# A linear-attention block with a ternary FFN on eight cores: sums of weights on VectorE, fewer chunks at once, one more pair, and a new order at the head of the FFN

## The chip, the cores and the metric

The kernel runs on the eight cores of one Trainium2 chip, each with TensorE (PE), VectorE (DVE), ScalarE (ACT), GpSimd (POOL) and SyncE (SP, here the queue that issues the DMAs). The cores don't talk to each other. The metric is the device time of the slowest core in microseconds.

## The reference

For 4096 tokens of 512 numbers, in float32:

```
x   = layernorm(x + attention(x));  x = layernorm(x + ffn(x))
attention: xn = rms_norm(x); q, k, v = silu(xn Wq'), silu(xn Wk'), silu(xn Wv'); g = sigmoid(xn Wg')
           o_i = sum over j <= i of (q_i . k_j) v_j          (causal, linear: no softmax)
           returns (o * g) Wp'
ffn:       W -> clip(round(W / s), -1, 1) * s with s = mean|W|, for W_up, W_gate, W_down
           returns (silu(x W_up') * (x W_gate')) W_down'     (2048 hidden)
```

Because attention is linear, the tokens ahead of a core's own 512 enter only through the state, the sum of k_j v_j'.

## The kernel before

**Tiling.** Each core owns 512 tokens and gets the 3584 tokens (PREFIX = 28 chunks of 128) that may stand ahead of them, zeros where there are none. It computes k and v of all 28 chunks, adds k'v into four PSUM banks (state), then does its own tokens, the gate, the output projection, a layer norm and the FFN. A float32 product is made of three passes of fp32r matmuls: every operand is split into a high part (a copy, on ScalarE) and a low part (a subtraction, on VectorE), and high x high, high x low and low x high are added up (`passes`, L511).

**Three kinds of chunks.** Chunks 0 to 3 (FIRST = 4) are done *at once* while the weights arrive: for each of four quarters of Wv and Wk `early` (L531) multiplies all four chunks, v into the banks work[0..3], k into state[0..3]. Chunks 4 and 5 are done *alone* (`project`, L539: 12 matmuls each for k and v). Chunks 6 to 27 are done in *pairs* q = 1..11 (`pair`, L591) by a scheme of seven half-size products instead of eight (P1, P2, P6, P7, P5, P3, P4, six matmuls each), which needs sums of x (S1 to S4, `combine_x`) and sums of weights (T1 to T4, `combine_weights`). The four quarters of a pair are called K_A, V_B, V_A, K_B. `add_to_state(c)` (L579) is 12 matmuls for each chunk c.

**Norms.** rms_norm is a factor for each token. For chunks at once and alone it goes into the scale of silu (`function_of`, L925: silu from the bank with that scale, then a copy that is the high part; `low_part`, L1253, is VectorE's low part). For pairs x itself is scaled: `square_x(q)` (ScalarE, L992) squares the rows of two chunks, `norms_of(q)` (GpSimd, L1641) makes factors, `spread_norms(q)` (PE, L564) spreads them over partitions by two small matmuls, `scale_x(q)` (VectorE, L1271) multiplies, `combine_x(q)` adds up, and `split_x`, `split_combined` (ScalarE) and `low_x`, `low_combined` (VectorE) split. `square_x(q)` reads `rows`, which has two slots: the third load, rows(2), waits until the first slot's rows were squared (`load_rows`, L420).

**Order.** Every engine runs one list in the order written; nothing is reordered, and semaphores carry the waits. SP's list (L450 to L507) loads quarters of x and weights, rows and x of pairs, and pieces of FFN weights. ScalarE's loop over pairs (L1063) has, for each q: copy of P1 (`keep`), silu and high part of K_A, `square_x(q + 2)`, `split_x(q + 1)`, copy of P6, `split_combined(q + 1)`, copy of P5, sums of FFN pieces (`sum_piece`), V_B, V_A. PE needs the copy of P6 before it adds S1 to the same bank.

**Head of the FFN.** After the output projection four tiles of 128 tokens pass residual and statistics (VectorE), variance to factor (GpSimd), y (ScalarE, `norm_y`), four PE transposes, a high part (ScalarE, `high_y`), a low part (VectorE, `low_y`) and a copy (ScalarE, `copy_y`). Two hidden tiles are done whole (`expand`, `contract_whole`), 14 in seven pairs by the same seven products (`ffn_first` to `ffn_sixth`), for which `combine_y` makes sums of y, split by `high_y_t` and `low_y_t`. At the end the last tile of out is stored in two parts, both by SP.

## Time and profile before

| what | us |
|---|---|
| timed runs: median (lowest to highest of 3) | 393.64 (393.56 to 393.9) |
| profiled execution, its own time | 393.11 |
| its span on the slowest core, core 1 (all cores) | 391.4 (390.4 to 391.4) |
| PE busy / VectorE / ScalarE / GpSimd, on core 1 | 383.6 / 279.4 / 236.6 / 111.1 |

The span runs from the first to the last instruction of a core; the time has some 1.7 us more around it. PE's matmuls are pipelined: a row of n matmuls shows the time from the first start to the last end, and the price of one is the distance between starts. "Idle before" in brackets names what ended an engine's wait.

### The profile page before, as it was taken

The page shows a single profiled execution, that of the slowest core. Times are in us where ns is not written, and L with a number is a line of the kernel's source. Part 1 is how long each engine was busy: PE and PEld are TensorE (multiplying, and loading weights), DVE is VectorE, ACT ScalarE, POOL GpSimd, SP SyncE. Part 2 cuts the span into 40 slices and gives each one's busy share as a digit, 9 for nine tenths or more (in the row PEclk, how much of TensorE's full clock was granted, in tenths as well). Part 3 has the DMA queues.
Part 4 walks back from the last instruction along what each step waited for, and adds up shares of the span by engine and source line. Part 5 has one row for each costly group of instructions (what it writes and reads, how often), then busy time and mean ns, then how long its engine had stood idle before and what let it go on. Part 6 is the DMA issues. An engine that isn't in the chain of part 4 may idle for free.

```text
span 391.4 us, 5648 instructions; the slowest of 8 cores (390.4 to 391.4 us)
## 1 busy us (share of the span) xinstructions
PE 383.6 (98%) x2070; PEld 314.0 (80%) x2070; DVE 279.4 (71%) x390; ACT 236.6 (60%) x407; POOL 111.1 (28%) x125
## 2 busy tenths in 40 slices
PE   8999999999999999999999999999999999999994
PEld 7888888888888888888888888888887868878543
DVE  3547994769889876789875669986856585666654
ACT  5579588787778688767668637354311666566300
POOL 1078922304414303054001000000795219400011
PEclk9999999999999999999999999999999999999998
DMA  7999622701766416033171751440000000000001
GB/s 194 300 260 322 214 90 76 261 5 54 216 163 212 162 69 201 2 107 123 40 224 44 186 192 55 161 161 2 0 0 2 2 1 3 2 0 2 2 38 70
DMA packets 12411, 41.25 MB, mean 105 GB/s; under 512 B 1376, under 2 KB 1632, under 8 KB 12256
## 3 DMA queue, kind: packets, MB, share of 16 engines
q1 hardware_dynamic: 12384, 40.90, 33.2%
q8 instruction: 16, 0.26, 0.3%
q14 instruction: 11, 0.09, 0.1%
HBM read 39.85 MB, written 1.05 MB: 104 GB/s over the span
## 4 chain that ended last, share of the span: by engine, by line
PE 93%; DVE 2%; issue 1%; ACT 1%; DMA 1%; POOL 0%; POOLq 0%; SPq 0%
PE work L514 45%; PE state L514 24%; PE state L796 9%; PE work L766 4%; PE work L534 3%; PE state L534 3%; PE work L796 2%; DMA raw_vk<-w_vk 1%; PE state L759 1%; PE work L732 1%; DVE stats L1600 1%; DVE y L1597 1%; PE work L575 0%; POOL rstd L1717 0%; DVE y L1612 0%
## 5 line engine op out<-in xcount | busy, mean ns | idle before, releaser
L514 PE MATMUL state<-kv_parts 128*128 128x512 f32 x336 | 83.1, 391 | 0.0
L514 PEld LDWEIGHTS state<-kv_parts 128*128 128x128 f32 x336 | 62.4, 188 | 12.6
L1262 DVE TENSOR_TENSOR kv_parts<-t,kv_parts 128x512 fp32r<-128x512 f32 x56 | 44.8, 804 | 22.5 <-ACT kv_parts L979 17.4
L972 ACT ACTIVATE t<-t,rest 128x512 f32<-128x512 f32 x33 | 23.8, 720 | 22.4 <-DVE t L1321 22.4
L514 PE MATMUL work<-w_t,x_odd 128*128 128x512 f32 x144 | 35.6, 389 | 0.0
L1637 POOL TENSOR_SCALAR ssq<-ssq 128x2 f32<-128x2 f32 (+1 forms) x13 | 6.9, 528 | 100.7 <-ACT rows L997 86.6
L514 PE MATMUL work<-w_kv,x_even 128*128 128x512 f32 x138 | 33.5, 390 | 0.0
L514 PEld LDWEIGHTS work<-w_t,x_odd 128*128 128x128 f32 x144 | 27.0, 188 | 5.6
L514 PEld LDWEIGHTS work<-w_kv,x_even 128*128 128x128 f32 x138 | 25.8, 188 | 5.3
L514 PE MATMUL work<-w_t,x_even 128*128 128x512 f32 x120 | 29.6, 389 | 0.0
L979 ACT ACTIVATE kv_parts<-t 128x512 fp32r<-128x512 f32 x44 | 27.7, 630 | 1.1
L1692 POOL TENSOR_TENSOR s_codes<-codes 128x512 fp8e4<-128x512 fp8e4 x7 | 8.1, 1161 | 70.5 <-DVE sT L1262 57.0
L766 PE MATMUL work<-codes,hT 128*128 128x512 fp8e4 (+1 forms) x128 | 27.1, 366 | 0.7 <-DVE hT L1529 0.7
L514 PE MATMUL work<-w_kv,x_odd 128*128 128x512 f32 x108 | 26.6, 390 | 0.0
L514 PEld LDWEIGHTS work<-w_t,x_even 128*128 128x128 f32 x120 | 22.5, 188 | 4.7
L1321 DVE TENSOR_TENSOR t<-work,of_p_p 128x512 f32<-128x512 f32 x22 | 15.1, 687 | 12.3 <-ACT of_p_p L990 12.3
L514 PEld LDWEIGHTS work<-w_kv,x_odd 128*128 128x128 f32 x108 | 20.2, 188 | 4.4 <-DVE x_odd L1301 0.3
L766 PEld LDWEIGHTS work<-codes,hT 128*128 128x128 f16 x128 | 12.5, 98 | 13.0 <-DVE hT L1529 1.0
L796 PE MATMUL state<-y_t,s_codes 128*128 128x256 f16 x168 | 21.6, 273 | 0.0
L1183 ACT ACTIVATE of_f<-state 128x512 f32<-128x512 f32 x21 | 12.5, 595 | 14.7 <-PE state L796 14.6
L990 ACT ACTIVATE of_p_p<-work 128x512 f32<-128x512 f32 x22 | 12.9, 588 | 13.6 <-PE work L514 13.6
L997 ACT ACTIVATE rows<-rows 128x512 f32<-128x512 f32 x28 | 17.3, 617 | 2.7 <-DMA rows<-x_rows 2.7
(195 smaller groups left out, 797.1 us busy)
## 6 DMA issues: line engine op xcount, KB each, us to landing
rows<-x_rows SPq DMA_DIRECT2D x14, 512.0 KB, 6.7
x_raw<-x_pairs SPq DMA_DIRECT2D x12, 512.0 KB, 7.5
stage_r<-w_ffn SPq DMA_DIRECT2D x10, 512.0 KB, 7.7
stage_e<-w_ffn SPq DMA_DIRECT2D x8, 512.0 KB, 5.8
stage_s<-w_ffn SPq DMA_DIRECT2D x8, 512.0 KB, 6.1
late<-w_late SPq DMA_DIRECT2D x6, 512.0 KB, 6.0
stage_c<-w_ffn SPq DMA_DIRECT2D x6, 512.0 KB, 4.2
raw_vk<-w_vk SPq DMA_DIRECT2D x8, 256.0 KB, 7.1
```

The lines of the kernel that those rows point to most:

```text
L514: mm = pe.matmul(dst, lhs(a), rhs(b), start=start and n == 0, stop=stop and n == 2, skip_group_check=True)
L534: mm = pe.matmul(bank((kind, t))[:], x_early[:, a, k, t * P:(t + 1) * P], w_kv[:, n, b, k, :], start=k == 0 and (a, b) == PARTS[0], stop=k ...
L766: mm = pe.matmul(dst, hT[:, part, t, tt * P:(tt + 1) * P], codes[:, 2 * ET + t, cols], start=t == 0 and part == 0, stop=t == ET - 1 and pa ...
L796: mm = pe.matmul(dst[:, n * HALF:(n + 1) * HALF], block(WHOLE + 2 * s + n, k), other(part, k), start=start and first, stop=k == 1 and part ...
L972: act.activation(slot32(use), src, ACT.Silu, scale=rest[:, use[1]:use[1] + 1]).then_inc(quarter_silu, 1)
L979: act.activation(parts_of(use, 0), slot32(use), ACT.Copy).then_inc(hi_ready, 1)
L990: act.activation(dst[:], bank_y(q)[:], ACT.Copy).then_inc(snapshot_taken, 1)
L997: act.activation(src, src, ACT.Square, accum_out=ssq[:, c:c + 1]).then_inc(ssq_ready, 1)
L1183: act.activation(dst, ffn_banks(s)[0][:], ACT.Copy).then_inc(ffn_kept[name], 1)
L1262: dve.tensor_tensor(parts_of(use, 1), slot32(use)[:, 0:cols], parts_of(use, 0).bitcast(F32), ALU.subtract).then_inc(lo_ready, 1)
L1321: dve.tensor_tensor(slot32(use), src[:], kept[:], ALU.add).then_inc(quarter_added, 1)
L1692: pool.tensor_tensor(s1, a21, a22, ALU.add, saturate=False).then_inc(s_codes_ready, 1)
```

## The change

It moves the four sums of weights and the high parts of them from GpSimd to VectorE. Three chunks are done at once, one (chunk 3, loaded by a DMA of its own) alone, and chunks 4 to 27 in twelve pairs q = 0..11. The orders of the first stage on SP, ScalarE and VectorE are rewritten for that, the additions to the state stand behind the lone chunk, and in pair 0 the norms of pair 1 are spread behind product S3. Three FFN pieces are summed in later pairs. At the head of the FFN the last tile of y is made on VectorE from mean and factor; the sums of y are made in two halves of tokens of 128 columns; `contract_whole` stands later on PE. ScalarE issues the last store itself. The core of the diff:

```diff
 FIRST = 4
+AT_ONCE = 3
...
 
-EARLY = [("fv", t) for t in range(FIRST)] + [("fk", t) for t in range(FIRST)]
-PLAIN = [(kind, c) for c in range(FIRST, FIRST + 2) for kind in ("pk", "pv")]
+EARLY = [("fv", t) for t in range(AT_ONCE)] + [("fk", t) for t in range(AT_ONCE)]
...
 
-PAIRED = [use for q in range(1, PAIRS) for use in quarters(q)]
-SPLIT = ([("fv", 0), ("fv", 1)] + EARLY[FIRST:] + [("fv", 2), ("fv", 3)] + PLAIN + PAIRED
+PAIRED = [use for q in range(PAIRS) for use in quarters(q)]
+SPLIT = ([("fk", 0), ("fv", 0), ("fk", 1), ("fk", 2), ("fv", 1), ("fv", 2)] + PLAIN + PAIRED
...
-SUMS = {0: [0, 1, 2, 16], 1: [3, 4, 17], 2: [5, 6, 7], 3: [18], 4: [8, 9], 5: [10, 11], 6: [14, 15, 19], 7: [12, 13], 8: [20],
+SUMS = {0: [0, 1, 2], 1: [3, 4, 16], 2: [5, 6, 7], 3: [17], 4: [8, 9, 18], 5: [10, 11], 6: [14, 15, 19], 7: [12, 13], 8: [20],
...
         if use in PLAIN:
-            return work[PLAIN.index(use)]
+            return work[3] if kind == "pk" else work[0]
...
     def norm_bank(q):
-        return bank_y(q)
+        return bank_y(q) if q else work[1]
...
         for k in range(KT):
-            sp.dma_start(raw_first[:, k, :], x_first[k]).then_inc(first_loaded[k], 16)
+            sp.dma_start(raw_first[:, k, 0:AT_ONCE * P], x_first[k][:, 0:AT_ONCE * P]).then_inc(first_loaded[k], 16)
             for n in (V_, K_):
                 sp.dma_start(raw_vk[:, k, n, :], w_vk[k, n]).then_inc(vk_loaded[k][n], 16)
+        sp.dma_start(raw_first[:, :, AT_ONCE * P:FIRST * P],
+                     x_first.rearrange("k p t -> p k t")[:, :, AT_ONCE * P:FIRST * P]).then_inc(plain_loaded, 16)
         load_rows(0)
+        load_rows(1)
         load_x(0)
...
         sp.wait_ge(firstlo_ready, KT)
+        sp.wait_ge(plainlo_ready, 1)
         for n in range(RESIDENT, RESIDENT + 2):
             load_piece(n)
         load_rows(4)
-        load_x(2)
-        load_rows(5)
-        sp.wait_ge(bank_full, len(EARLY))
-        load_piece(STREAM)
         sp.wait_ge(traw_ready, 4)
         for n in range(RESIDENT + 2, RESIDENT + 4):
             load_piece(n)
+        sp.wait_ge(bank_full, len(EARLY) + len(PLAIN))
+        load_piece(STREAM)
         for q in range(PAIRS):
-            if 0 < q and q + 3 < PAIRS:
...
             if q == PAIRS - 2:
...
-            pe.wait_ge(bank_read, ORDER_ROWS["fv", PLAIN.index((kind, c))])
             for k in range(KT):
-                tile = k if c == FIRST else KT + (k + 2) % KT
-                block, first = tile // 2, tile % 2 * P
-                mm = passes(bank((kind, c))[:], lambda a: x_even[:, a, block, first:first + P],
+                mm = passes(bank((kind, c))[:], lambda a: x_early[:, a, k, c * P:(c + 1) * P],
                             lambda b: w_kv[:, n, b, k, :], k == 0, k == KT - 1)
...
-            pe.wait_ge(norm_ready, q)
+            pe.wait_ge(norm_ready, q + 1)
             pe.wait_ge(ident_ready, 1)
-            if q == 1:
-                pe.wait_ge(bank_read, ORDER_ROWS["pv", FIRST])
-            elif q == 2:
-                pe.wait_ge(bank_read, ORDER_ROWS["pv", FIRST + 1])
+            if q == 0:
+                pe.wait_ge(bank_read, ORDER_ROWS["fv", 1])
...
+            pe.wait_ge(x_scaled, q + 1)
+            if q == 0:
+                pe.wait_ge(bank_read, ORDER_ROWS["pk", AT_ONCE])
             multiply(q, bank_y(q), A11, k_rows(0))
-            if q == 1:
-                pe.wait_ge(bank_read, ORDER_ROWS["pk", FIRST])
+            if q == 0:
+                pe.wait_ge(bank_read, ORDER_ROWS["pv", AT_ONCE])
             else:
                 pe.wait_ge(quarter_added, added(q - 1, K_A))
             multiply(q, bank_x, A12, k_rows(2))
-            if q + 1 < PAIRS:
-                spread_norms(q + 1)
-            add_to_state(last_a)
+            if q:
+                if q + 1 < PAIRS:
+                    spread_norms(q + 1)
+                add_to_state(last_a)
             pe.wait_ge(xlo_ready, x_split(q))
             pe.wait_ge(snapshot_taken, snapshot(q, "P1"))
-            pe.wait_ge(tlo_ready, 2)
+            pe.wait_ge(tlo_ready, 1)
             multiply(q, bank_y(q), S2, of_t(T2), start=False)
-            if q == 1:
-                pe.wait_ge(bank_read, ORDER_ROWS["pk", FIRST + 1])
+            if q == 0:
+                pe.wait_ge(bank_read, ORDER_ROWS["fv", 2])
                 pe.wait_ge(tlo_ready, 3)
             else:
                 pe.wait_ge(quarter_added, added(q - 1, K_B))
             multiply(q, bank_z, S3, of_t(T3))
+            if q == 0:
+                spread_norms(1)
             add_to_state(last_b, range(1))
             pe.wait_ge(snapshot_taken, snapshot(q, "P6"))
...
-        a, b = chunks_of(0)
-        pe.wait_ge(xlo_ready, x_split(0))
-        project("pk", K_, a)
-        project("pv", V_, a)
+        pe.wait_ge(plainlo_ready, 1)
+        project("pk", K_, AT_ONCE)
+        pe.wait_ge(bank_read, ORDER_ROWS["fv", 0])
+        project("pv", V_, AT_ONCE)
         add_to_state(0)
-        project("pk", K_, b)
-        add_to_state(1)
-        spread_norms(1)
-        project("pv", V_, b)
-        add_to_state(2)
-        add_to_state(3)
-        for q in range(1, PAIRS):
+        spread_norms(0)
+        for c in range(1, AT_ONCE):
+            add_to_state(c)
+        for q in range(PAIRS):
...
         def transpose_y(tt):
-            pe.wait_ge(y_ready, tt + 1)
...
         ffn_first(0)
-        contract_whole(0)
         ffn_second(0)
         ffn_first(1)
+        contract_whole(0)
+        ffn_third(0)
         contract_whole(1)
-        ffn_third(0)
         for s in range(1, FFN_PAIRS + 1):
...
         for k in range(KT):
             split_early(k)
-        square_x(-2)
-        square_x(-1)
         split_plain()
-        for use in SPLIT[:2]:
+        for q in range(-2, 1):
+            square_x(q)
+        for use in EARLY_SPLIT:
             function_of(use)
-        square_x(0)
-        for use in SPLIT[2:2 + FIRST]:
-            function_of(use)
+        split_x(0)
+        split_combined(0)
         square_x(1)
-        for use in SPLIT[2 + FIRST:2 * FIRST]:
-            function_of(use)
-        function_of(PLAIN[0])
-        function_of(PLAIN[1])
-        sum_piece(SUMS[0][0])
-        function_of(PLAIN[2])
-        square_x(2)
-        split_x(1)
-        function_of(PLAIN[3])
-        split_combined(1)
-        for t in SUMS[0][1:]:
-            sum_piece(t)
-
-        for q in range(1, PAIRS):
-            if q > 1:
+
+        for q in range(PAIRS):
+            if q:
                 silu_of(q - 1, K_B)
...
 
-        for tt in range(TT):
+        for tt in range(TT - 1):
             norm_y(tt)
             high_y(tt)
-            if tt == TT - 1:
-                copy_y(2)
-            elif tt:
+            if tt:
                 copy_y(tt - 1)
+        copy_y(TT - 2)
+        high_y(TT - 1)
         copy_y(TT - 1)
...
 
         silu_whole(0)
+        high_y_t(0)
         silu_whole(1)
...
         ffn_keep(0, "P1")
-        high_y_t(0)
+        high_whole(0)
+        high_y_t(1)
         high_whole(1)
-        high_y_t(1)
...
+        act.wait_ge(last_half_ready, 1)
+        act.dma_start(out[TT - 1][:, LAST_PARTS[1]], last).then_inc(last_stored, 16)
...
+
+            (b11, b12), (b21, b22) = ([raw_vk[:, 2 * half:2 * half + 2, which, :] for which in (K_, V_)] for half in range(2))
+            t1, t2, t3, t4 = (t_raw[:, n] for n in range(4))
+            if first:
+                dve.tensor_tensor(t1, b12, b11, ALU.subtract).then_inc(traw_ready, 1)
+                return
+            dve.tensor_tensor(t3, b22, b12, ALU.subtract).then_inc(traw_ready, 1)
+            dve.wait_ge(traw_ready, 1)
+            dve.tensor_tensor(t2, b22, t1, ALU.subtract).then_inc(traw_ready, 1)
+            dve.wait_ge(traw_ready, 3)
+            dve.tensor_tensor(t4, b21, t2, ALU.subtract).then_inc(traw_ready, 1)
 
         def scale_x(q):
...
-        def low_t(n):
+        def split_t(n, order):
+
             dve.wait_ge(traw_ready, 4)
...
-        for k in range(KT):
+        for k in range(2):
+            low_early(k)
+        combine_weights(True)
+        for k in range(2, KT):
             low_early(k)
         low_plain()
-        for use in SPLIT[:2 * FIRST]:
+        combine_weights(False)
+        for order, n in enumerate((T2, T3, T1)):
+            split_t(n, order + 1)
+        for use in EARLY_SPLIT[:5]:
             low_part(use)
-        low_part(PLAIN[0])
-        low_part(PLAIN[1])
-        for n in range(2):
-            low_t(n)
-        scale_x(1)
-        combine_x(1)
-        low_part(PLAIN[2])
-        low_x(1)
-        low_t(2)
-        low_combined(1)
-        low_part(PLAIN[3])
-        low_t(3)
-
-        for q in range(1, PAIRS):
-            if q > 1:
+        scale_x(0)
+        combine_x(0)
+        low_part(EARLY_SPLIT[5])
+        low_x(0)
+        low_part(EARLY_SPLIT[6])
+        low_combined(0)
...
+        last = TT - 1
+        for tt in range(last):
             add_residual(tt)
         low_y(0)
-        add_residual(3)
+        add_residual(last)
+        dve.wait_ge(mean_ready, TT)
+        dve.tensor_scalar(ln[:, last, 1:2], ln[:, last, 1:2], LN_EPS, None, ALU.add).then_inc(last_var_ready, 1)
         low_y(1)
+        dve.wait_ge(rstd_ready, TT)
+        dve.tensor_scalar(y32[:, last, :], u32[:, last, :], ln[:, last, 0:1], rstd[:, last:TT], ALU.subtract,
+                          ALU.mult).then_inc(last_y_ready, 1)
         low_y(2)
-        low_y(3)
-
-        def combine_y(n):
-
-            dve.wait_ge(y_copied, TT)
-            dve.wait_ge(oglo_ready, KT)
-            (b11, b12), (b21, b22) = ([y_columns[:, 2 * half:2 * half + 2, t * HALF:(t + 1) * HALF] for t in range(2)] for half in range(2))
...
+            if first:
+                dve.wait_ge(y_copied, TT - 1 + half)
+                dve.wait_ge(oglo_ready, KT)
                 dve.tensor_tensor(t1, b12, b11, ALU.subtract).then_inc(y_combined, 1)
                 dve.tensor_tensor(t3, b22, b12, ALU.subtract).then_inc(y_combined, 1)
-            elif n == 1:
-                dve.wait_ge(y_combined, 1)
+            else:
+                dve.wait_ge(y_combined, 4 * half + 1)
                 dve.tensor_tensor(t2, b22, t1, ALU.subtract).then_inc(y_combined, 1)
-            else:
-                dve.wait_ge(y_combined, 3)
+                dve.wait_ge(y_combined, 4 * half + 3)
                 dve.tensor_tensor(t4, b21, t2, ALU.subtract).then_inc(y_combined, 1)
+
+        combine_y(0, True)
+        low_y(last)
+        combine_y(0, False)
+        combine_y(1, True)
+        combine_y(1, False)
...
-        combine_y(0)
         dve.wait_ge(scales_ready, 3)
         hidden_whole(0)
-        combine_y(1)
+        low_y_t(0)
         low_whole(0)
         hidden_whole(1)
-        low_y_t(0)
-        combine_y(2)
+        low_y_t(1)
         low_whole(1)
...
+        pool.tensor_tensor(rstd[:, TT - 1:TT], ln[:, TT - 1, 1:2], minus_half[:, 0:1], ALU.pow).then_inc(rstd_ready, 1)
         pool.wait_ge(y_tlo_ready, 2)
```

## Rows read from the trace of the kernel before

**Rows 1.** The page: the chain that ended last, shares of the span by engine.

```profile
PE 93%; DVE 2%; issue 1%; ACT 1%; DMA 1%; POOL 0%; POOLq 0%; SPq 0%
```

**Rows 2.** Windows of core 1: stretch, busy us (count), PEclk, DMA share, GB/s.

```profile
50.09:204.00 153.91, 153.91 (x689) 127.58 (x689) 123.55 (x179) 116.88 (x209) 39.08 (x48) 1.00 0.39 124
300.00:322.60 22.60, 21.27 (x217) 17.22 (x216) 16.19 (x26) 13.41 (x21) 5.25 (x13) 1.00 0.01 1
388.00:391.40 3.40, 0.00 (x0) 0.00 (x0) 0.48 (x1) 0.40 (x1) 0.26 (x1) 0.65 0.23 77
```

**Rows 3.** Chain of waits, first 30 us: start us, us, what.

```profile
5.74 3.45 PE work L534 x12
9.19 2.72 PE state L534 x12
...
28.23 1.81 PE work L514 x8
```

**Rows 4.** Timeline of VectorE near 15 us: start us, us, instruction, count.

```profile
15.13 1.52 DVE L1234 TENSOR_TENSOR w_kv<-raw_vk,w_kv 128x512 fp32r<-128x512 f32 x2
```

**Rows 5.** Line L424 between 17 and 20 us, core 1, then core 4.

```profile
L424 SPq DMA_DIRECT2D rows<-x_rows x1: 327/327/327, 17.9 to 17.9; - x1
...
DMA to landing us min/median/max: 6.5/6.5/6.5
...
L424 SPq DMA_DIRECT2D rows<-x_rows x1: 328/328/328, 17.9 to 17.9; - x1
...
DMA to landing us min/median/max: 3.9/3.9/3.9
```

**Rows 6.** Timeline of the engines, 52 to 59 us, ahead of pair 2.

```profile
52.96 0.33 PE L575 MATMUL work<-ident_r,norm 128*128 128x128 f32 x2
...
53.13 2.96 PE L514 MATMUL state<-kv_parts 128*128 128x512 f32 x12
...
54.63 1.21 DVE L1277 TENSOR_TENSOR x_raw<-x_raw,work 128x1024 f32<-128x1024 f32 x1
...
57.33 0.83 ACT L1015 ACTIVATE x_even<-x_raw 128x768 fp32r<-128x768 f32 x1
57.42 0.68 DVE L1262 TENSOR_TENSOR kv_parts<-t,kv_parts 128x512 fp32r<-128x512 f32 x1
...
58.06 0.58 ACT L990 ACTIVATE of_p<-work 128x512 f32<-128x512 f32 x1
```

**Rows 7.** VectorE's groups by line and form: busy us, mean ns, idle before.

```profile
L1343 DVE TENSOR_SCALAR below<-stage_r,nthr 128x1024 f16<-128x1024 f32 x8 | 6.0, 748 | 0.1
...
L1268 DVE TENSOR_TENSOR x_even<-x_raw,x_even 128x1024 fp32r<-128x1024 f32 x1 | 1.2, 1226 | 5.7 <-ACT x_even L1001 5.7
```

**Rows 8.** Timeline of ScalarE, 16.5 to 28 us.

```profile
20.00 0.63 ACT L997 ACTIVATE rows<-rows 128x512 f32<-128x512 f32 x1 [2.12 <-DMA rows<-x_rows]
...
21.25 1.04 ACT L1001 ACTIVATE x_even<-x_raw 128x1024 fp32r<-128x1024 f32 x1
24.19 0.69 ACT L947 ACTIVATE t<-work,rms 128x512 f32<-128x512 f32 x1 [1.90 <-PE work L534]
...
25.45 0.67 ACT L947 ACTIVATE t<-work,rms 128x512 f32<-128x512 f32 x1
```

**Rows 9.** Timeline of the engines, 300 to 323 us, the FFN's head.

```profile
310.18 0.66 PE L732 MATMUL work<-ident,y 128*128 128x128 f32 x4 [0.53 <-ACT y L1126]
...
316.26 1.05 ACT L1141 ACTIVATE y_t<-y_t_raw 128x1024 f16<-128x1024 f32 x1
...
316.44 1.47 PE L766 MATMUL work<-codes,hT 128*128 128x512 fp8e4 x6 [0.70 <-DVE hT L1529]
...
317.34 1.22 DVE L1516 SCALAR_TENSOR_TENSOR y_t<-y_t_raw,y_t 128x1024 f16<-128x1024 f32 x1
```

**Rows 10.** Line L506, the last two stores: durations, starts, landing.

```profile
L506 SPq DMA_DIRECT2D out<-y x2: 332/380/429, 388.8 to 389.2; - x2
...
DMA to landing us min/median/max: 1.8/1.9/1.9
```

144 lines of the change are left out of this document (69 added, 75 removed).

## The prediction

> **What bounds the kernel now.** I read the page first. TensorE (PE) is in 93% of the chain that ended last, so a change counts only where it moves PE's stream [rows 1]. Then the windows: PE is busy through all of the first 153.9 us of the pairs, while the 22.6 us around the head of the FFN hold 1.3 us without a matmul [rows 2]. So I price two things: how many matmuls PE issues, and where PE will wait that it doesn't now. The chain of the first 30 us gives the price of a matmul: twelve with 512 columns advance PE by 2.72 us, 0.227 us each; only the first twelve take 3.45, 0.73 more, and from 9.19 us PE never waits [rows 3]. So the first stage is bound by PE and not by the arrival of weights.
>
> The profiled execution took 393.11 us (span 391.4 and 1.7 around it); the three timed runs have a median of 393.64, 0.53 above. I work out a difference on the profiled core 1 and add it to the median.
>
> **Matmuls saved.** Before: four chunks at once (4 x 24 matmuls) and two alone (2 x 24), 144. After: 3 x 24, 1 x 24, and one pair of seven products of six, 42: 138. Six fewer at 0.227 are -1.36 us. The twelfth pair needs one more spreading of norms, which costs PE 0.17 us (from 52.96 to 53.13, when the next matmul starts) [rows 6]. Additions to the state stay 28 x 12. Weights: with three chunks PE spends 18 x 0.227 = 4.1 us on each quarter of them, so its fourth begins near 5.74 + 0.73 + 3 x 4.1 = 18.7 us, and VectorE has split the last weights by 16.65 now [rows 4]. Even with the new sum T1 (1.23 us) put in between, 0.8 us is left. Cost nothing; if that cover went, up to 1.2 us.
>
> **Sums of weights on VectorE.** Four sums of 128x1024 at 1.23 us [rows 7], and for each a copy and a subtraction. A copy of this size from and to SBUF isn't in the trace; the nearest row, a one-source operation of 128x1024, took 0.75, the two-source one 1.23 [rows 7]: I take 0.75 and keep 1.23 as the other end. The low half of the lone chunk ends near 17.0, the three sums left end near 20.6, three splits of 1.9 near 26.3 (27.7 by the other end). TensorE first needs something behind them, the low parts of the first v, near 30. GpSimd's four sums and four copies go, but nobody on the chain waited for them. So the move is worth nothing either way.
>
> **Wait 1, the lone chunk's v: +2.2 us.** In the new order of ScalarE the squares of chunks 4 and 5 (square_x(0)) stand ahead of *all* functions of the first banks; before, two functions came first. These squares need rows(2), whose load can be issued only when the squares of rows(0) are done, near 17.9 us. In the trace it lands 6.5 us later on core 1, at 24.4, and 3.9 us later, at 21.8, on core 4: the latest and the earliest of the eight, of which four land after 23.6 and four before 22.5 [rows 5]. Nothing ahead of it in the queue gets smaller by then: the 64 KB cut from each of four loads come back as one load of 256 KB. From the landing: two squares 1.25 us (20.00 to 21.25), then the function of k of chunk 0 with its high part 1.26 (24.19 to 25.45), then silu of v of chunk 0, 0.67, which frees bank work[0] [rows 8]. Sum 3.2 with the signal: 27.65 us. PE meanwhile does 72 + 12 matmuls: 5.74 + 0.73 + 84 x 0.227 = 25.5, and then waits for this bank, since the v of the lone chunk goes to work[0]: 27.65 - 25.5 = 2.2 us. With the landing of core 4 it is 25.05, and no wait. Behind the waiting project stand all additions to the state, so PE has nothing else. Bounds 0 and 2.8 (the 512-byte rows of the lone chunk's load might push rows(0) by half a microsecond). I take core 1, because the slowest core is the time, and because with this wait it would be the slowest after, too.
>
> **Wait 2, the third chunk's sum: +1.0 us.** VectorE takes the low part of v of chunk 2 only after scale_x(0) and combine_x(0), and these start when PE has spread the norms, just before add_to_state(1). From spread to low part, by the rows of the next pair: spreading 0.33 and signal 0.05, scale to the end of the fourth sum 2.79 (54.63 to 57.42), low part 0.68: 3.9 us [rows 6]. PE has 0.17 + 12 x 0.227 = 2.9 us of work in between. It waits 1.0 (0.8 to 1.2), on every core.
>
> **Wait 3, in pair 0: +2.2 us.** spread_norms(1) stands behind product S3, and only three matmuls (0.68 us) behind it PE needs the copy of P6. On ScalarE that copy stands behind split_x(1), which needs scale_x(1) on VectorE, which needs the spread norms. Spread 0.33, signal 0.05, scale 1.21, split 0.73 till the copy starts, copy 0.58, signals 0.1: 3.0 us [rows 6]. PE's cover is 0.17 + 0.68 = 0.85. It waits 2.2 (2.0 to 2.4). In the other pairs 12 + 12 more matmuls lie between, 5.4 us, which is why the trace of before shows no such wait there. Later consumers in pair 0 (copy P5, V_B, the low half of T4) come 1 us or more before PE needs them.
>
> Rest of the first stages: sums of pieces 16, 17 and 18 move to a later pair; ScalarE has up to three pieces in a pair now too. Nothing.
>
> **Head of the FFN: -1.1 us.** PE waits 0.53 for the last y and 0.70 for the low half of the first hidden tile [rows 9]. With y of the last tile made on VectorE straight from mean and factor, ScalarE's queue and GpSimd's shift leave that chain, some 1.9 us: the first wait goes. The low half of the last yT is late next, by 0.15. The second wait goes because contract_whole(0) moves behind two products; next is the first half of the sums of y, whose high and low halves (1.05 and 1.22 us) now have to be there for P6: by my chain 316.1 against PE at 315.8, a wait of 0.3. With the pitch of transposes unchanged this leaves 1.23 + 0.3 - 0.45 = 1.1 (0.4 to 1.5).
>
> **Last store: -0.3 us.** Two stores leave SP's queue at 388.8 and 389.2 and land 1.9 and 1.8 us later [rows 10]. Issued by ScalarE the second starts beside the first: the end moves from 391.0 to 390.7. Bounds -0.4 and +0.3 (no DMA of ScalarE's queue is in the trace).
>
> **Sum.** -1.36 + 0.17 + 2.2 + 1.0 + 2.2 - 1.1 - 0.3 = +2.8 us: 395.9 by the profiled execution, 396.4 by the median.
>
> **A rule against the change.** PE's granted clock was 1.00 across the 0.5 and 0.7 us waits near the FFN, and 0.65 in the last 3.4 us, when no matmul ran [rows 2]. So it falls in some idleness, and waits 1 and 3 are longer than any wait inside the kernel now. The Trainium skill (TensorE: Matmul & The Clock Gate, section "Why this matters for your kernels") says that a gap in the middle of a kernel brings the clock down to its lower level and costs throughput behind it. By that rule the forecast would be too low; the third rival below is worked out from rows alone. No row shows an idle time between 0.7 and 3.4 us, so the trace speaks for neither.
>
> **Rivals.**
> 1. Rows(2) lands on every core as it did on core 4. Then wait 1 is 0, and the rest of the sum stands: 394.2. For it: on half of the cores it lands before 22.5. Against: one late core is enough. It decides at a landing of 25.5 - 3.2 = 22.3 us.
> 2. Not slower, by cover: waits 2 and 3 have one source, the way from the spread norms through scale_x to ScalarE and VectorE. Were that way covered (PE reaching the spread with scaled x not needed so soon, as in pairs 1 to 11), both go: 393.2, and without wait 1 391.0. It decides where the way takes less than 0.85 us, and by the rows it takes 3.0; so this needs an order of instructions that I misread.
> 3. The clock falls in wait 1 or 3. Matmuls at half of 2.4 GHz cost twice: an estimate from the start, where the first twelve took 0.73 more, is 0.73 us for a fall [rows 3]; with one or two, 397.1 to 397.9, say 397.5.
> 4. Three chunks are too little cover for the weights, and PE waits up to 1.2 us there: 397.6. Against: the slack of 2 us at the fourth quarter, 0.8 with T1 [rows 4].
>
> **Chances.** Forecast 0.62 (its own range 395.2 to 397.3), rivals 0.17, 0.10, 0.08 and 0.03. The time is that of the forecast, 396.4. A measurement tells 0.2% (0.8 us) from no change. Faster: 0.07 of rival 2 and 0.01 of rival 1. Same: 0.11 of rival 1, 0.03 of rival 2. Slower: the rest, 0.78. The range takes in rival 1 near its middle and both rivals above: 393.9 to 397.7.
>
> **What would show it.** In the trace of after: PE's wait for ScalarE ahead of the lone chunk's v ending some 3.2 us after rows(2) landed (wait 1); PE idle 1.0 us ahead of add_to_state(2), released by VectorE (wait 2); PE idle 2.2 us ahead of S1 of pair 0, released by ScalarE's copy, with split_x(1) right in front of it (wait 3); no wait over 0.2 us near the transposes; two last stores issued within 0.1 us. I am wrong if PE has no wait over 0.5 us between 20 and 55 us, or if P1 of pair 1 starts before 51 us on core 1.

## The result, and the profile after

The changed kernel takes 399.25 us (median of 397.42 to 400.03) against 393.77 before (the three runs known at the time of the forecast had 393.64): a ratio of 1.0133, interval 1.0106 to 1.0159. That is slower and clear of noise, as forecast, but 2.9 us above the 396.4 predicted and 1.55 above the upper end of the range. The profiled execution took 398.8 us with spans of 392.7 to 396.9 us on the eight cores, where before they were 390.4 to 391.4. So the change has also pulled the cores apart, and the slowest, core 7, is read here. In most runs of experiments 1 to 5, of the first kernel of 6 and of 7 some cores ran slower than the others throughout, whatever the kernel, so there traces and spans of the other cores, called undisturbed below, are compared and not times.

The page of after, its first line and the chain by engine, answers to [rows 1]:

```profile
span 396.9 us, 5668 instructions; the slowest of 8 cores (392.7 to 396.9 us)
...
PE 86%; DMA 4%; DVE 3%; issue 2%; SPq 2%; ACT 2%; POOL 0%; POOLq 0%; DVEq 0%
```

PE's share of the chain has fallen from 93% to 86%, and transfers hold 4%: other engines and the DMAs now set PE's pace somewhere. The timeline of PE on core 7 says where (start us, us, instruction, count, idle before):

```profile
7.96 2.27 PE L539 MATMUL state<-w_kv,x_early 128*128 128x512 f32 x9
10.66 2.35 PE L539 MATMUL work<-w_kv,x_early 128*128 128x512 f32 x9 [0.43 <-ACT w_kv L914]
...
23.07 2.88 PE L519 MATMUL work<-w_kv,x_early 128*128 128x512 f32 x12
28.35 4.58 PE L519 MATMUL work<-w_kv,x_early 128*128 128x512 f32 x12 [2.40 <-ACT t L952]
32.73 2.98 PE L519 MATMUL state<-kv_parts 128*128 128x512 f32 x12
35.54 0.33 PE L577 MATMUL work<-ident_r,norm 128*128 128x128 f32 x2
35.72 2.96 PE L519 MATMUL state<-kv_parts 128*128 128x512 f32 x12
39.46 3.06 PE L519 MATMUL state<-kv_parts 128*128 128x512 f32 x12 [0.78 <-DVE kv_parts L1254]
...
47.80 0.33 PE L577 MATMUL work<-ident_r,norm 128*128 128x128 f32 x2
47.97 0.91 PE L519 MATMUL state<-kv_parts 128*128 128x512 f32 x3
50.87 1.65 PE L519 MATMUL work<-w_t,x_even 128*128 128x512 f32 x6 [1.99 <-ACT of_p L993]
52.36 2.20 PE L519 MATMUL state<-kv_parts 128*128 128x512 f32 x9
...
57.12 2.88 PE L519 MATMUL work<-w_kv,x_odd 128*128 128x512 f32 x12
```

All three waits of the forecast stand in brackets: ahead of the lone chunk's v (28.35), of the third chunk's sum (39.46) and of S1 of pair 0 (50.87). What PE loses in each is a little more than the bracket, since the idle time is counted from a modelled end: start to start, less 0.227 for a matmul, it is 2.56, 0.95 and 2.16 us. Waits below are given in this way. Beside the first wait stands a row that the sum did not have: the twelve matmuls at 28.35 take 4.38 us to the next row, where twelve take 2.72. The timeline of the other engines shows what the three waits waited for:

```profile
25.15 0.63 ACT L1000 ACTIVATE rows<-rows 128x512 f32<-128x512 f32 x1 [4.63 <-DMA rows<-x_rows]
...
26.39 0.67 ACT L952 ACTIVATE t<-state,rms 128x512 f32<-128x512 f32 x1
27.63 0.67 ACT L952 ACTIVATE t<-work,rms 128x512 f32<-128x512 f32 x1
...
38.72 0.69 DVE L1254 TENSOR_TENSOR kv_parts<-t,kv_parts 128x512 fp32r<-128x512 f32 x1
...
48.24 1.22 DVE L1282 TENSOR_TENSOR x_raw<-x_raw,work 128x1024 f32<-128x1024 f32 x1 [2.21 <-PE work L577]
49.49 0.84 ACT L1017 ACTIVATE x_odd<-x_raw 128x768 fp32r<-128x768 f32 x1 [0.75 <-DVE x_raw L1282]
50.24 0.58 ACT L993 ACTIVATE of_p<-work 128x512 f32<-128x512 f32 x1
```

ScalarE waits 4.63 us for rows(2), squares, makes k's silu and then v's (27.63 + 0.67), and PE starts at 28.35, 3.2 us behind the landing, on which the squares start (25.15). Ahead of S1 the chain is the predicted one: scale 48.24, split_x(1) 49.49, copy 50.24, PE 50.87.

Windows of core 7, then of core 4, then of core 5 (columns as in [rows 2]: busy us of PE, PEld, DVE, ACT and POOL, PEclk, DMA share, GB/s):

```profile
28.30:30.00 1.70, 1.65 (x6) 1.37 (x7) 0.84 (x2) 1.64 (x3) 1.36 (x2) 0.84 0.79 234
30.00:32.00 2.00, 2.00 (x6) 1.52 (x6) 1.22 (x2) 1.97 (x4) 0.00 (x0) 0.50 1.01 354
32.00:34.00 2.00, 2.00 (x9) 1.60 (x8) 0.86 (x2) 1.94 (x5) 0.00 (x0) 0.78 1.08 336
...
306.87:329.47 22.60, 22.47 (x230) 18.44 (x229) 17.11 (x32) 13.62 (x22) 7.34 (x13) 1.00 0.00 1
...
50.00:52.00 2.00, 2.00 (x7) 1.57 (x6) 0.40 (x1) 1.03 (x2) 0.00 (x0) 0.55 0.43 121
...
50.00:52.00 2.00, 2.00 (x10) 1.68 (x9) 1.41 (x2) 2.00 (x4) 0.00 (x0) 1.00 0.52 137
```

The first three rows name the cause of the slow matmuls: behind the 2.56 us wait, when PE had done some five matmuls again, the granted clock fell from 1.00 to 0.50, its lower level (1.2 of 2.4 GHz), and eight matmuls ran at that speed before it rose. On core 4 the same happened behind wait 3 (0.55 at 50 to 52 us), on core 5 it didn't (1.00), though both waited 2.17 us. The fourth row answers to the window of [rows 2] around the head of the FFN, 6.87 us later: 0.13 us without a matmul instead of 1.33.

### The profile page after: what moved, and what is told of

The parts are those of the page before. It is cut to its first block, busy times and chain, and to the rows that moved or that the text cites. A ratio compares the mean times of both kernels' runs of the same rounds, so it can differ in the third digit from the quotient of the medians.

```text
span 396.9 us, 5668 instructions; the slowest of 8 cores (392.7 to 396.9 us)
## 1 busy us (share of the span) xinstructions
PE 384.6 (97%) x2066; PEld 313.2 (79%) x2066; DVE 285.7 (72%) x414; ACT 238.5 (60%) x411; POOL 94.8 (24%) x118
## 4 chain that ended last, share of the span: by engine, by line
PE 86%; DMA 4%; DVE 3%; issue 2%; SPq 2%; ACT 2%; POOL 0%; POOLq 0%; DVEq 0%
PE work L519 46%; PE state L519 23%; PE state L800 9%; PE work L770 4%; DMA rows<-x_rows 4%; PE work L800 2%; PE state L763 1%; SPq L457 1%; DVE x_raw L1282 1%; PE work L736 1%; ACT rows L1000 1%; DVE stats L1616 1%; DVE y L1613 1%; PE work L577 1%; SPq L455 0%
## 5 line engine op out<-in xcount | busy, mean ns | idle before, releaser
L1254 DVE TENSOR_TENSOR kv_parts<-t,kv_parts 128x512 fp32r<-128x512 f32 x56 | 38.6, 688 | 24.0 <-ACT kv_parts L982 20.5
L975 ACT ACTIVATE t<-t,rest 128x512 f32<-128x512 f32 x36 | 25.9, 719 | 23.8 <-DVE t L1326 23.7
L519 PE MATMUL work<-w_t,x_even 128*128 128x512 f32 x144 | 35.7, 390 | 2.0 <-ACT of_p L993 2.0
L519 PEld LDWEIGHTS work<-w_t,x_even 128*128 128x128 f32 x144 | 27.0, 188 | 8.0 <-ACT of_p L993 2.4
L982 ACT ACTIVATE kv_parts<-t 128x512 fp32r<-128x512 f32 x48 | 30.2, 630 | 1.2
L519 PE MATMUL work<-w_kv,x_even 128*128 128x512 f32 x108 | 26.4, 389 | 0.0
L1690 POOL TENSOR_TENSOR s_codes<-codes 128x512 fp8e4<-128x512 fp8e4 x7 | 9.5, 1356 | 68.7 <-DVE sT L1254 57.3
L1326 DVE TENSOR_TENSOR t<-work,of_p_p 128x512 f32<-128x512 f32 x24 | 16.5, 688 | 12.8 <-ACT of_p_p L993 11.9
L993 ACT ACTIVATE of_p_p<-work 128x512 f32<-128x512 f32 x24 | 14.1, 589 | 16.0 <-PE work L519 16.0
L519 PEld LDWEIGHTS work<-w_kv,x_even 128*128 128x128 f32 x108 | 20.3, 188 | 4.2
L1000 ACT ACTIVATE rows<-rows 128x512 f32<-128x512 f32 x28 | 17.3, 618 | 6.0 <-DMA rows<-x_rows 6.0
```

The lines of the kernel that those rows point to most:

```text
L519: mm = pe.matmul(dst, lhs(a), rhs(b), start=start and n == 0, stop=stop and n == 2, skip_group_check=True)
L975: act.activation(slot32(use), src, ACT.Silu, scale=rest[:, use[1]:use[1] + 1]).then_inc(quarter_silu, 1)
L982: act.activation(parts_of(use, 0), slot32(use), ACT.Copy).then_inc(hi_ready, 1)
L993: act.activation(dst[:], bank_y(q)[:], ACT.Copy).then_inc(snapshot_taken, 1)
L1000: act.activation(src, src, ACT.Square, accum_out=ssq[:, c:c + 1]).then_inc(ssq_ready, 1)
L1254: dve.tensor_tensor(parts_of(use, 1), slot32(use)[:, 0:cols], parts_of(use, 0).bitcast(F32), ALU.subtract).then_inc(lo_ready, 1)
```

## Experiments

**1. Wait 1 alone taken away.**

```diff
-        for q in range(-2, 1):
+        for q in range(-2, 0):
             square_x(q)
-        for use in EARLY_SPLIT:
+        for use in EARLY_SPLIT[:3]:
             function_of(use)
+        square_x(0)
+        for use in EARLY_SPLIT[3:]:
+            function_of(use)
```

> Squares of chunks 4 and 5 behind the first three functions on ScalarE instead of ahead of all. Theory (three waits of PE, each as large as its chain, and behind a wait of some 2 us in some cores eight matmuls at half clock, 1.6 us): the wait ahead of the lone chunk's v goes on every core (0 instead of 0 to 2.6 us); the waits of 0.94 and 2.17 us stay, and some cores still run at half clock behind the second of these. Time about 396.5. Rival A (the half clock comes from something else than a wait, the start or the load of the first stage): it stays on as many cores and also at other places. Rival B (PE only waits for the same thing later): the 0.94 us wait grows by what the first loses, and the time stays near 399.

**2. Wait 3 alone taken away**, by spreading the norms of pair 1 earlier.

```diff
             multiply(q, bank_z, S3, of_t(T3))
-            if q == 0:
-                spread_norms(1)
...
             multiply(q, bank_x, A12, k_rows(2))
+            if q + 1 < PAIRS:
+                spread_norms(q + 1)
             if q:
-                if q + 1 < PAIRS:
-                    spread_norms(q + 1)
                 add_to_state(last_a)
```

> In pair 0 the norms of pair 1 are spread behind product P2 instead of behind S3. Theory: the wait of 2.17 us ahead of S1 goes on all eight cores (under 0.2 us left), and with it every stretch at half clock behind it; the waits for rows(2) (0 to 2.6 us) and of 0.94 us stay, and a core with more than 2 us of the former can still fall to half clock there. Time 396 to 397. Rival A (half clock has another cause): cores still fall behind S1 of pair 0. Rival B: S2 or S3 now waits for VectorE by as much, and the time stays near 399.

Rows of PE's timeline on core 6 of the first of the two, of its 24 matmuls of the lone chunk and of S1:

```profile
22.43 5.60 PE L519 MATMUL work<-w_kv,x_early 128*128 128x512 f32 x24
...
46.60 2.75 PE L519 MATMUL work<-w_t,x_even 128*128 128x512 f32 x6 [2.00 <-ACT of_p L993]
```

Without square_x(0) in front, k and v of the lone chunk run in one row of 24: wait 1 has gone, on every core. Waits 2 and 3 stand at 0.94 and 2.17. Behind wait 3 six matmuls take 2.55 us to the next row, where after on core 7 had 1.49: the lower clock again. In the second kernel wait 3 shrank to 1.27 us, not under 0.2 as expected: with scaled x early, the copy of P6 still stands behind silu and high part of K_A, square_x(2) and split_x(1) on ScalarE. On none of the eight cores did the clock fall behind that shorter wait: from S1 to pair 1 it is 6.25 to 6.29 us.

**3. All three orders mended** (wait 2 by taking the low part of v of chunk 2 ahead of scale_x(0)):

```diff
-        for use in EARLY_SPLIT[:5]:
+        for use in EARLY_SPLIT[:6]:
             low_part(use)
         scale_x(0)
         combine_x(0)
-        low_part(EARLY_SPLIT[5])
```

> Both orders of before these runs and a third: the low part of v of chunk 2 ahead of scale_x(0) and combine_x(0) on VectorE. Theory: no wait of PE over 0.3 us between 20 and 60 us, granted clock 1.00 there on all cores; what is left of the loss is the start (0.3 to 1.8 us until the first weights of k are split). Pair 1 begins at 49 to 50 us on most cores instead of 52.8 to 57.1, time about 392.0, faster than before by 0.3 to 0.5%. Rival A (the extra work on VectorE, or the twelfth pair, costs somewhere else): time 394 to 396 with no wait left in the first stage. Rival B (the waits have a common source in the loads): the waits come back at other instructions, time over 396.

Waits 1 and 2 are gone, but the expected end of all waits over 0.3 us did not come: on cores 2, 3, 6 and 7 up to 0.7 us is left ahead of add_to_state(0), 0.45 to 0.48 ahead of the norms of pair 1 and 0.7 ahead of S1. Pair 1 starts at 50.2 to 51.1 us there, where after had 52.8 to 57.1. So the three orders are the cause of most of the loss.

**4. The clock behind wait 3.** Eight matmuls that compute nothing are put into the wait, so that PE isn't idle; whatever else could slow the matmuls behind it stays.

```diff
             add_to_state(last_b, range(1))
+            if q == 0:
+                pe.wait_ge(quarter_added, added(0, K_A))
+                for _ in range(8):
+                    pe.matmul(work[0][:], w_kv[:, 0, 0, 0, 0:P], w_kv[:, 0, 0, 0, :], start=True, stop=True, skip_group_check=True)
```

> The changed kernel with eight more matmuls of 512 columns, whose result nobody reads, in the 2.17 us wait ahead of S1 of pair 0. Theory (the half clock follows PE's idleness): the copy that PE waits for comes when it did, PE is idle for under 0.5 us, and no core falls to half clock behind this wait: from S1 to the first product of pair 1 it takes 6.25 us on all eight cores, instead of 7.9 on some. A core that waits over 2 us for rows(2) can still fall there. Time 397 to 398.5. Rival (the clock falls by something else than the wait): 7.9 us on two or three cores as now. If the eight matmuls cost their own 1.8 us, the wait was not what held PE, and the time is 400.

Timeline of PE on core 4 of that kernel:

```profile
48.64 2.00 PE L626 MATMUL work<-w_kv 128*128 128x512 f32 x8
50.80 1.65 PE L519 MATMUL work<-w_t,x_even 128*128 128x512 f32 x6 [0.17 <-ACT of_p L997]
52.30 2.20 PE L519 MATMUL state<-kv_parts 128*128 128x512 f32 x9
...
57.06 2.88 PE L519 MATMUL work<-w_kv,x_odd 128*128 128x512 f32 x12
```

The filler ends before the copy that PE waits for, so it costs nothing, and from S1 to pair 1 it is 6.26 us here and 6.25 to 6.29 on cores 2 to 7. In after it was 6.25 or 6.26 on six cores and 7.89 and 7.88 on cores 2 and 4. The kernel of experiment 1, measured beside this one with wait 3 untouched, had 7.84 to 7.88 on three of the same six cores, and the one of experiment 2 beside them, with 1.27 us of wait, on none. So the lower clock follows PE's idleness, and one fall costs 1.63 us. Wait 1, untouched here, brought it on core 7 again (2.86 us) and not on core 2 (2.04).

**5. Leftovers mended in the order of ScalarE and PE.** On top of experiment 3, pair 0 copies P6 before square_x(2) and split_x(1), and add_to_state(0) takes the banks in the order in which they come (tile 3 first). Then the same with the lone chunk's x loaded together with the other three again.

```diff
             high_of(q, K_A)
+            if q == 0:
+                keep(q, "P6", of_p6)
             if q + 2 < PAIRS:
                 square_x(q + 2)
...
-            for t in tiles:
+            for t in tiles if c else (3, 0, 1, 2):
```

> The changed kernel with four orders mended: squares of chunks 4 and 5 behind three functions; low part of v of chunk 2 ahead of scale_x(0); in pair 0 the copy of P6 ahead of square_x(2) and split_x(1) on ScalarE (the norms of pair 1 stay behind S3); the first addition to the state begins with the tile whose bank holds no k. Theory (three waits and the half clock behind them are the loss): no wait of PE over 0.3 us between 20 and 60 us, clock 1.00 there; pair 1 begins at 48.5 to 50.5 us; time 391.5 to 392.5, faster than before by 0.3 to 0.6%. Rival A (other parts of the change cost too): no waits, yet 393 or more. Rival B (a wait removed comes back one instruction later): waits of 0.5 to 2 us at other places, 394 or more.

> The same, but the first loads bring all four chunks of a quarter at once, as before the change, and the lone chunk has no load of its own. Question: PE's waits of 0.3 to 1.8 us at the first quarter of weights. Theory (three chunks put only nine matmuls, 2.0 us, between the first v and the first k, so a late load of k's weights shows): the same waits on some cores, time within 0.5 us of e7_best; rows(0) lands about 1 us earlier. Rival (the shorter rows of 1536 and 512 bytes make the loads slow): these waits go on all cores, and the time falls by 0.5 to 1 us.

On undisturbed cores the spans are 390.3 to 392.3 and, with full loads, 390.1 to 391.0: as before the change, with pair 1 at 49.5 to 51.5 and 49.1 to 50.2 where before had 49.2 to 50.1. The three waits are gone, and still there is no gain from six matmuls fewer, although the head of the FFN, which alone is worth 1.4 us (experiment 6), is in both kernels: the expected 391.5 to 392.5 us did not come. With full loads one run took 393.11 us, where the kernel before had 393.13 and 393.26 beside it. Full loads leave waits at the first quarter too (over the first 72 matmuls PE loses 0.1 to 2.2 us without them and 0.2 to 1.8 with them), so the rival that the shorter rows cause these waits fell; the first rows land at 16.6 us instead of 17.1 (medians of the cores). The timeline of PE (core 0, full loads) shows two new ones:

```profile
46.25 1.66 PE L517 MATMUL work<-w_kv,x_even 128*128 128x512 f32 x6 [0.46 <-ACT of_p_p L991]
...
52.82 3.02 PE L517 MATMUL state<-kv_parts 128*128 128x512 f32 x12 [0.66 <-DVE kv_parts L1259]
```

**6. The head of the FFN alone**: the kernel before, with the diff's head and last store and nothing of its first stage; then with the last store by SP, as before (the diff is of the second against the first).

```diff
+        sp.wait_ge(last_half_ready, 1)
+        sp.dma_start(out[TT - 1][:, LAST_PARTS[1]], y32[:, TT - 1, LAST_PARTS[1]]).then_inc(last_stored, 16)
         sp.wait_ge(out_stored, 16 * TT)
         sp.wait_ge(last_stored, 16)
...
-        act.wait_ge(last_half_ready, 1)
-        act.dma_start(out[TT - 1][:, LAST_PARTS[1]], last).then_inc(last_stored, 16)
```

> The kernel before with the head of the FFN and the last store of the change alone. Theory: from the first matmul of the output projection to the last matmul 1.4 us less, the last store no gain, time 392.2 (0.35% faster). Rival A (the head's gain is the three chunks' shifted buffers or lighter GpSimd): 393 or more. Rival B (the store pays too): 391.9.

> The kernel before with the new head of the FFN alone, last store by SP as in the kernel before. Theory: the head is worth 1.4 us and the store by ScalarE is worth nothing or costs 0.1 to 0.2 us (last matmul to the end of the span took 5.2 to 5.4 with it, 5.1 without). So: last matmul to end 5.0 to 5.2, span 389.0 to 389.9 on all cores, time 392.1 by the median of the kernel before, ratio 0.996. Rival (the store by ScalarE does save its 0.3): last matmul to end 5.4 or more, time 392.5.

The head alone gave spans of 389.2 to 389.4 on undisturbed cores, and one run of 391.69 us. With the store by SP: 392.0 us, ratio 0.996 (0.9946 to 0.9974), all cores between 389.3 and 390.4. From the first matmul of the output projection to the start of the last matmul it took 91.5 us on every core of both kernels and of after, and 92.9 in before. From there to the end it took 5.2 to 5.6 us, and 5.2 to 5.3 with ScalarE's store, so neither place of the store can be told from the other; the head is what counts.

**7. Sums of weights back on GpSimd**, in the version of experiment 5; VectorE then takes its low parts of T behind the first functions.

```diff
-        combine_weights(False)
-        for order, n in enumerate((T2, T3, T1)):
-            split_t(n, order + 1)
...
+            pool.tensor_tensor(t1, top[1], top[0], ALU.subtract).then_inc(traw_ready, 1)
+            pool.tensor_tensor(t3, bottom[1], top[1], ALU.subtract).then_inc(traw_ready, 1)
...
+            for n in (T2, T3, T1, T4):
+                pool.tensor_copy(w_t[:, 0, n], t_raw[:, n]).then_inc(thi_ready, 1)
```

> e7_best with the four sums of weights and their high copies on GpSimd again, the splits on VectorE later. Theory (nobody on the chain waits for the sums): time within 0.6 us of e7_best; VectorE's low parts between 25 and 40 us take 1.3 us and more instead of 0.7 where GpSimd runs sums, and that may cost PE up to 1 us at the first additions to the state. Rival (the sums on VectorE were needed to have twelve pairs at all): P6 of pair 0 waits for the low half of T2 by 2 us or more, time over 394.

My theory missed: spans of 396.7 to 397.9, one run of 400.03 us, pair 1 at 56.1 to 57.2. The rival had the time (over 394) but not the place: P6 of pair 0 waits for the low half of T2 on three cores only, by 0.9 us. Timeline of VectorE, GpSimd and PE on core 1:

```profile
34.34 1.87 DVE L1287 TENSOR_TENSOR even_raw<-x_raw 128x256 f32<-128x256 f32 x1
36.13 1.25 DVE L1288 TENSOR_TENSOR even_raw<-x_raw 128x256 f32<-128x256 f32 x1
...
33.52 2.40 POOL L1658 TENSOR_TENSOR t_raw<-raw_vk,t_raw 128x1024 f32<-128x1024 f32 x1
35.99 4.64 POOL L1661 CAST w_t<-t_raw 128x1024 fp32r<-128x1024 f32 x4
...
32.53 0.44 PE L577 MATMUL work<-ident_r,norm 128*128 128x128 f32 x2 [0.81 <-POOL norm L1669]
...
41.50 4.55 PE L519 MATMUL work<-w_kv,x_even 128*128 128x512 f32 x12 [3.01 <-DVE x_even L1297]
```

A sum of x that takes 0.43 us in after takes 1.87 and 1.25 beside GpSimd's operations; the four take 5.4 us instead of 1.6, and PE waits 3.2 for what follows, and behind it matmuls run at half speed on five of eight cores. So VectorE is slowed beside GpSimd. That is not all of the loss: the norms of pair 0, which stand behind three of the sums in GpSimd's list, come 0.8 to 1.8 us late, and S1 waits 1.4 to 1.9 us more; no run separates these parts. The kernel before shows the slower low parts too, where PE had no need of them (timeline of core 1):

```profile
37.96 3.87 DVE L1262 TENSOR_TENSOR kv_parts<-t,kv_parts 128x512 fp32r<-128x512 f32 x2 [0.55 <-ACT kv_parts L959]
...
37.43 2.40 POOL L1665 TENSOR_TENSOR t_raw<-raw_vk,t_raw 128x1024 f32<-128x1024 f32 x1
39.90 6.79 POOL L1668 CAST w_t<-t_raw 128x1024 fp32r<-128x1024 f32 x4
```

Two low parts take 1.9 us each there; [rows 6] has one at 0.68. The Trainium skill (SBUF — State Buffer, section "SBUF: two separate sides") has a lock for it: VectorE and GpSimd share a pair of ports, and an operation of VectorE with two SBUF inputs and one of GpSimd that reads SBUF hold it in turn, the other one blocked. The rows agree: beside the four casts, 1.16 us each, the sums take 1.14 to 1.25 us, about one cast for one sum.

**8. The two leftovers of experiment 5.** In pair 0, P5 is copied before split_combined(1), and the third FFN piece is summed behind V_A; then that piece is taken out of pair 0 altogether. Both store by SP.

```diff
+            else:
+                keep(q, "P5", of_p1_p5)
             if q + 1 < PAIRS:
                 split_combined(q + 1)
...
-SUMS = {0: [0, 1, 2], 1: [3, 4, 16], 2: [5, 6, 7], 3: [17], 4: [8, 9, 18], 5: [10, 11], 6: [14, 15, 19], 7: [12, 13], 8: [20],
+SUMS = {0: [0, 1], 1: [2, 3, 4], 2: [5, 6, 7], 3: [16], 4: [8, 9, 17], 5: [10, 11, 18], 6: [14, 15, 19], 7: [12, 13], 8: [20],
```

> The changed kernel with all three waits mended and full loads of the first chunks, and now also with the copy of P5 of pair 0 ahead of split_combined(1), the third FFN piece of pair 0 summed behind V_A, and the last store by SP as before. My theory (the first stage loses its six saved matmuls to waits that each have one place in the order): the 0.62 us ahead of the product S4 of pair 0 and the 0.87 us ahead of add_to_state(4) go, both to under 0.2, so P1 of pair 1 starts at 48.4 to 49.4 and the span is 388.4 to 389.6 on undisturbed cores, 1.5 us less than with full loads alone; time 390.5, faster than the kernel before by 3 us. Rival (the arrival of weights is the limit and gives back what is cut behind it): P1 of pair 1 stays at 49.1 to 50.2, span 390 to 391.

> The version with all waits mended, with one edit: the third FFN piece of pair 0 is summed in pair 1, and pieces 16, 17 and 18 one or two pairs later, so that ScalarE has two pieces in pair 0. In the run before this the wait of 0.87 us ahead of add_to_state(4) had gone, but a wait of 0.91 to 0.94 us had come on every core ahead of S1 of pair 1, where PE waits for the copy of P6. Theory (ScalarE's list in pair 0 is too full, and the piece moved only pushes the wait on): with the piece out of pair 0 neither wait is there (under 0.2), own tokens start 0.8 to 0.9 us earlier for the same start of pair 1, spans of 388.9 to 390.2, time 392.2: no slower than the head of the FFN alone (392.0), still not clearly below it, because the first stage loses 0.5 to 1.5 us at its start to weights. Rival (the wait moves on again into pair 2, or the stream of FFN pieces comes late): 0.5 to 1 us appears elsewhere before own tokens and the time stays at 393.

The first took 393.18 us, ratio 0.9985 (0.9969 to 1.0). Both leftovers had gone, but a wait of 0.91 to 0.94 had come ahead of S1 of pair 1. In the second that is gone too: from pair 1 to the own tokens it is 167.96 to 168.01 us on every core, where before had 168.03 to 168.05, and it took 392.26 us, ratio 0.9949 (0.9927 to 0.997). PE's timeline of its fastest core, core 0, for the place of wait 3:

```profile
41.75 0.90 PE L519 MATMUL state<-kv_parts 128*128 128x512 f32 x3
42.49 1.54 PE L519 MATMUL work<-w_t,x_even 128*128 128x512 f32 x6
...
48.63 2.88 PE L519 MATMUL work<-w_kv,x_odd 128*128 128x512 f32 x12
```

So the change with its orders mended beats the kernel before, but by no more than its head does alone (392.26 and 392.0 us). The two ratios come from two comparisons whose kernel before differed, with medians of 394.67 and 393.41: in 5 of 12 and in 6 of 23 of its executions one or two of its cores took some 2 us longer than the rest. The cores of the mended kernel reach pair 1 between 48.63 and 51.03 us (mean 49.7), where the head alone had 49.4 to 50.1 (mean 49.7). So no run shows a gain from the twelfth pair. What sets its cores apart lies at the start: on the slowest, cores 6 and 7, the first nine matmuls stand 0.43 us apart behind a wait of 0.8 to 1.0 for the first weights, and core 1 still waits 0.79 for the lone chunk's v and some 0.6 ahead of add_to_state(1).

## Why the prediction was wrong, step by step

Terms of the sum, predicted, and measured on core 7 of after against core 1 of before:

| step | predicted | measured |
|---|---|---|
| six matmuls fewer; one more spreading | -1.36 + 0.17 | the same (pitch 0.227, 47.80 to 47.97) |
| weights and start | 0 | +0.44 |
| wait 1 | +2.2 | +2.56 |
| lower clock behind wait 1 | a rival at 0.73 | +1.66 |
| wait 2; wait 3 | +1.0; +2.2 | +0.95; +2.16 |
| what is left of the 7.03 up to pair 1 (57.12 - 50.09) | 0 | +0.45 |
| eleven pairs | 0 | -0.15 |
| head of the FFN | -1.1 | -1.41 |
| last store | -0.3 | +0.08 |
| sum | +2.8 | +5.55 (spans: 396.9 - 391.4 = 5.5) |

**The waits were right** in place and cause, and waits 2 and 3 in size: 0.94 to 0.95 and 2.16 to 2.17 on all eight cores. Wait 1 was 0 to 2.56 by core, since it hangs on the landing of rows(2), and the 3.2 us from landing to PE held on all six cores that waited. But I took core 1 for the late one, by its landing before; there rows(2) landed at 22.4 us and the wait was 0.63, and the landing at 25.1 was core 7's. That one core of eight would be about as late as core 1 had been was a guess that came true, and that it would be core 1 was wrong. The matmuls saved came as counted and vanished under the waits. None of the signs of being wrong came (pair 1 starts at 52.77 us on core 1), and rivals 1 and 2 fell with that.

**The step that failed is the clock**, which the sum put at nothing and left to the third rival. I had its places right (waits 1 and 3) and gave it a chance of 0.08 and a price of 0.73 us; on core 7 it cost 1.66. By an estimate from these numbers, 399.25 less 1.66 is 397.6, just inside the range. Two errors sit there. The price was taken from the start of the kernel [rows 3], where the trace has two long intervals between matmuls, 0.56 and 0.43, and then the usual 0.23, and where the granted clock reads 1.00, so that row shows no fall; a fall inside the kernel costs about eight matmuls at twice the pitch, 8 x 0.2 = 1.6 us. And the chance was thought of for one core, while the time is that of the slowest of eight: waits of 2.16 to 2.56 us stood on every core, and the clock fell on three of them. The rule that I set against the rows in the prediction (Trainium skill, TensorE: Matmul & The Clock Gate, section "Why this matters for your kernels": a gap in the middle of a kernel lowers the clock) asks for a longer gap than any of these waits, so by its letter it would not have raised the forecast as I wrote; the measured falls decide. Why the clock falls behind one wait and not behind another of the same length, no run here explains. It seems to spread the times of after too. Only one of its runs has a trace, but the mean granted clock of each core is known for all four: in the traced one it is 0.992 to 0.994 on just the three cores that fell, 2, 4 and 7, and 0.998 on the rest. By that sign two cores fell in the run of 397.42 us, three in 398.8, six in 399.7 and seven in 400.03.

**The start was priced at the wrong quarter and on one core.** I worked out the slack at the fourth quarter of weights. The first is the tight one: V of it covers only 9 matmuls (2.0 us) now, and then PE needs the first K weights. These rows of PE's timeline are from core 0 and core 5 of after:

```profile
8.97 2.36 PE L539 MATMUL state<-w_kv,x_early 128*128 128x512 f32 x9 [1.10 <-ACT w_kv L914]
...
6.77 3.91 PE L539 MATMUL work<-w_kv,x_early 128*128 128x512 f32 x9 [1.46 <-ACT w_kv L914]
```

Core 0 loses 1.26 us ahead of the first k, cores 2 and 4 some 0.95; before, twelve matmuls covered it. Core 5 starts late at 6.77, and its nine matmuls take 3.75 us to the next row. They stand 0.43 us apart, though the column of the granted clock has 1.00 there; I leave that cause open. On core 7 this stage cost only 0.44 more than on core 1 of before, but it is what the mended kernel of experiment 8 still pays. This is the fourth rival, at another quarter than I looked at. The half microsecond by which the bounds of wait 1 let the lone chunk's load push rows(0) showed as well: it lands at 17.3 us instead of 16.7 (medians of the eight cores).

**Two more terms put at nothing** stood hidden behind the three waits: the later consumers in pair 0 and the three FFN pieces there cost 0.6 and 0.7 us once these waits were gone (experiments 5 and 8).

**Sums on VectorE "worth nothing" was wrong** for this order, as experiment 7 shows, though it moved no number of the sum: I asked who waits for GpSimd and not what GpSimd does to VectorE. Their own durations came as priced (sum 1.22, copy 0.69, low part 1.23, the last of three ending at 26.5 against 26.3 forecast).

**Head of the FFN: right in mechanism, 0.3 short.** I took the brackets of [rows 9], 0.53 and 0.70, and added 0.3 without naming a row for it; start to start PE lost 0.69 and 0.86 there, 0.32 more than the brackets, so that term fits, though no row in the forecast stands for it. What I took off for new delays was too much: 0.45, where the wait at the sums of y is 0.20 and the last yT costs PE nothing to speak of. In the timeline y of the last tile, made on VectorE, is there 1.3 us before PE's last transposes, and the product that needs the high and the low half of these sums starts 0.1 behind the low half (321.49 + 1.23 = 322.72):

```profile
314.53 0.55 DVE L1506 TENSOR_SCALAR y<-u,ln,rstd 128x512 f32<-128x512 f32 x1
316.36 0.60 PE L736 MATMUL work<-ident,y 128*128 128x128 f32 x4
...
321.49 1.23 DVE L1535 SCALAR_TENSOR_TENSOR y_t<-y_t_raw,y_t 128x1024 f16<-128x1024 f32 x1
322.82 1.03 PE L800 MATMUL state<-y_t,s_codes 128*128 128x256 f16 x8
```

**The last store** leaves at once (394.3 both), but lands later than [rows 10] had it. Here are ScalarE's and then SP's, each with its landing:

```profile
L1215 ACTq DMA_DIRECT2D out<-y x1: 387/387/387, 394.3 to 394.3; - x1
...
DMA to landing us min/median/max: 2.2/2.2/2.2
...
L510 SPq DMA_DIRECT2D out<-y x1: 332/332/332, 394.3 to 394.3; - x1
...
DMA to landing us min/median/max: 2.0/2.0/2.0
```

2.2 and 2.0 us instead of 1.9 and 1.8 (on the eight cores 2.17 to 2.29 and 2.00 to 2.10, where before had 1.87 to 1.99 and 1.75 to 2.06): what the earlier issue gave went back in the landing.

## What to carry to other kernels

When an order is rewritten, follow each new wait to the instruction in front of it in its engine's list. That gave three waits within 0.4 us here, the first of them on another core than forecast, and the same reading mended them. Then ask of the longest of these waits what the clock does behind them, on the slowest of all cores, and price a fall from matmuls at half speed (here 1.6 us). Cover for transfers was thinnest at the first tile here and not at the last, and an engine that nobody waits for can still slow the one beside it.

## What I had not expected of the hardware

Wait 3 was 2.16 to 2.17 us on all eight cores of one execution, and behind it the clock fell on two and stayed on six. Waits of 2.22 (experiment 2) and 2.04 (experiment 4) left it where it was, those of 2.56 and 2.86 brought it down, and in experiment 7 one of 1.84 did on one core while five of 3.2 did and two didn't: the length of a wait alone does not tell. VectorE's sums of 128x256 took 1.14 to 1.87 us beside GpSimd instead of 0.43. Two stores issued at the same moment took 2.0 to 2.3 us to land, and two issued 0.4 us apart 1.75 to 2.06.
